# Soft mixture's combination: one strided reduction each for maximum and sum, and the product in quarters

### What does this kernel compute?

```python
logits = (jnp.einsum('tzd,ed->tze', x, phi_w) + phi_b).reshape(t, z, n, p)   # n = 64, p = 32
...
C = jax.nn.softmax(logits, axis=2)
...
Y = jnp.einsum('tznp,npH->tzH', C, Y_tilde)
```

### What was edited?

Each tree becomes one `tensor_reduce` that reads the 64 experts of a slot at a stride of 32 elements. GpSimd's product becomes four instructions of 512 columns, each with its own signal, and TensorE waits for each quarter before it turns it. The waits on the product's semaphore count in quarters.

```diff
-                def fold(dst, rows, op):
-                    width = SL // 2
-                    ch.link(nc.vector.tensor_tensor(tree[:, :], rows[:, 0:width], rows[:, width:SL], op))
-                    while width > 2 * NP:
-                        width //= 2
-                        ch.link(nc.vector.tensor_tensor(tree[:, 0:width], tree[:, 0:width], tree[:, width:2 * width], op))
-                    ch.link(nc.vector.tensor_tensor(dst, tree[:, 0:NP], tree[:, NP:2 * NP], op))
+                def over_experts(dst, rows, op):
+                    ch.link(nc.vector.tensor_reduce(dst, rows.rearrange("p (n q) -> p q n", q=NP), AX.X, op))
...
-                    fold(m[:, n % 2, :], LG[:, n % LOADS, :], ALU.max)
+                    over_experts(m[:, n % 2, :], LG[:, n % LOADS, :], ALU.max)
                     if n >= 2:
-                        dve.wait_ge(s_cw, n - 1)
+                        dve.wait_ge(s_cw, QB4 * (n - 1))
...
-                    fold(r[:, n % 2, :], LC[:, n % 2, :], ALU.add)
+                    over_experts(r[:, n % 2, :], LC[:, n % 2, :], ALU.add)
...
-                    nc.gpsimd.tensor_tensor(CW[:, n % 2, :].rearrange("p (n q) -> p n q", q=NP),
-                                            LC[:, n % 2, :].rearrange("p (n q) -> p n q", q=NP),
-                                            r[:, n % 2, :].unsqueeze(1).to_broadcast([P, NE, NP]), ALU.mult).then_inc(s_cw, 1)
+                    for q in range(QB4):
+                        cols = slice(q * QW, (q + 1) * QW)
+                        nc.gpsimd.tensor_tensor(CW[:, n % 2, cols].rearrange("p (n q) -> p n q", q=NP),
+                                                LC[:, n % 2, cols].rearrange("p (n q) -> p n q", q=NP),
+                                                r[:, n % 2, :].unsqueeze(1).to_broadcast([P, NE // QB4, NP]),
+                                                ALU.mult).then_inc(s_cw, 1)
...
-                    pe.wait_ge(s_cw, n + 1)
                     for q in range(QB4 + 1):
                         if q < QB4:
+                            pe.wait_ge(s_cw, n * QB4 + q + 1)
```

More of the change, by code:

```diff
@@ L2474, in soft_moe_stage @@
             CT = sb("CT", [P, 2, SC, P])
-            tree, m, r = sb("tree", [P, SL // 2]), sb("m", [P, 2, NP]), sb("r", [P, 2, NP])
+            m, r = sb("m", [P, 2, NP]), sb("r", [P, 2, NP])
             outs = [ctx.enter_context(nc.psum_tensor(f"l1c_o{i}", [P, D], F32)) for i in range(2)]
```

### Where does the old version spend its time?

One profiled execution on the slowest core, in us unless ns is written; L12 is line 12 of the kernel. 1 busy time (PEld: TensorE's weight loads), 2 busy tenths in 40 slices (PEclk: granted clock), 3 DMA queues, 4 the chain that ended last, 5 costly groups with the idle time before them and its releaser, 6 DMA issues. The chain is left out here.

```text
span 6139.7 us, 67726 instructions
## 1 busy us (share of the span) xinstructions
PE 5197.4 (85%) x24307; PEld 3082.3 (50%) x24466; DVE 4052.5 (66%) x7089; ACT 2541.7 (41%) x4370; POOL 1340.8 (22%) x795
## 2 busy tenths in 40 slices
PE   5888888897788887897677699999799959999798
PEld 2343333443344445676566334343688824333687
DVE  5666666654566666776899555554676666665787
ACT  3554554552455552232233255545444424455222
POOL 1434344440133332232233100000000022222000
PEclk8999999999999998898788699999899979999899
DMA  1000000000000001114321232321100042341000
GB/s 52 4 4 4 4 4 4 1 1 5 25 4 8 7 1 52 57 74 137 132 78 48 62 72 42 73 39 35 47 1 1 1 83 53 66 76 35 27 1 28
DMA packets 144385, 221.98 MB, mean 36 GB/s; under 512 B 21410, under 2 KB 78196, under 8 KB 139700
## 3 DMA queue, kind: packets, MB, share of 16 engines
q1 hardware_dynamic: 144052, 217.65, 14.0%
HBM read 146.28 MB, written 71.30 MB: 35 GB/s over the span
## 5 line engine op out<-in xcount | busy, mean ns | idle before, releaser
L416 POOL TENSOR_TENSOR l0x_SU<-l0x_SU,l0x_PT 128x1024 f32<-128x1024 f32 x192 | 463.0, 2411 | 344.0 <-ACT l0x_PT L632 343.0
L1423 DVE TENSOR_REDUCE l2x_negm<-l2x_d 128x2 bf16<-128x1024 f32 x256 | 315.0, 1231 | 251.5 <-PE l2x_d L1178 245.1
L1423 DVE TENSOR_REDUCE l3x_negm<-l3x_d 128x2 bf16<-128x1024 f32 x256 | 311.6, 1229 | 169.7 <-PE l3x_d L1175 165.8
L632 ACT ACTIVATE l0x_PT<-l0x_a 128x512 f32<-128x512 f32 x512 | 279.8, 595 | 346.4 <-PE l0x_a L522 343.6
L1291 ACT ACTIVATE l2x_PT<-l2x_a 128x512 f32<-128x512 f32 x512 | 278.0, 595 | 300.5 <-PE l2x_a L1206 251.7
L799 DVE TENSOR_REDUCE l0x_mpart<-l0x_d 128x2 f32<-128x1024 f32 x256 | 305.9, 1218 | 144.9 <-PE l0x_d L492 141.2
L1291 ACT ACTIVATE l3x_PT<-l3x_a 128x512 f32<-128x512 f32 x512 | 278.0, 595 | 229.6 <-PE l3x_a L1206 144.3
L533 PE MATMUL l0x_o<-l0x_PT,l0x_V 128*64 128x512 f32 x1024 | 297.6, 661 | 8.5 <-ACT l0x_OS L638 8.4
L521 PE MATMUL l0x_a<-l0x_QA,l0x_KHI 128*128 128x512 f32 x512 | 243.5, 476 | 63.8 <-ACT l0x_PT L632 63.8
L2589 PE MATMUL l1c_o<-l1f_XS,l1c_CT 128*128 128x256 f32 x1024 | 272.1, 419 | 6.2 <-ACT l1c_CT L2556 6.2
L1088 POOL TENSOR_TENSOR l3x_DG<-ident_b,l3x_negm 128x256 bf16<-128x256 bf16 x256 | 157.1, 619 | 531.1 <-DVE l3x_negm L1423 280.7
(11 more groups left out here) (543 smaller groups left out, 13234.3 us busy)
## 6 DMA issues: line engine op xcount, KB each, us to landing
l1f_logits<-l1a_LR SPq DMA_DIRECT2D x128, 256.0 KB, 2.4
l1c_LG<-l1f_logits SPq DMA_DIRECT2D x32, 1024.0 KB, 4.8
l1b_EW<-in_L_expert_w SPq DMA_DIRECT2D x16, 1024.0 KB, 9.1
l2x_scr<-l2x_KN SPq DMA_DIRECT2D x16, 1024.0 KB, 4.3
l3x_scr<-l3x_KN SPq DMA_DIRECT2D x16, 1024.0 KB, 4.3
l2x_KD<-l2x_scr SPq DMA_DIRECT2D x96, 128.0 KB, 6.5
l2x_QD<-l2x_scr SPq DMA_DIRECT2D x96, 128.0 KB, 9.1
l3x_KD<-l3x_scr SPq DMA_DIRECT2D x96, 128.0 KB, 5.9
```

Source lines behind the costliest of these rows:

```text
L416: nc.gpsimd.tensor_tensor(total, so_far, PT[:, i % NPAIR, :, :], ALU.add).then_inc(s_su, 1)
L632: nc.scalar.activation(PT[:, i % NPAIR, e, :], A.slot(fill)[:, :], ACT.Exp).then_inc(A.emptied, 1)
L1423: nc.vector.tensor_reduce(dst[:, 2 * h:2 * h + 2, 0], out[:, :, :], AX.X, ALU.max, negate=True)\
```

### How long did it take before?

| what | value |
|---|---|
| median of 3 runs | 6138.71 us (6134.18 to 6145.78) |
| profiled execution, its own time | 6141.79 us |
| its span in the profile | 6139.7 us |
| VectorE busy in the span | 4052.5 us (66%) |
| TensorE busy in the span | 5197.4 us (85%) |
| GpSimd busy in the span | 1340.8 us (22%) |
| the stage's VectorE work | first start 2947.8 us, last 3393.4 us |

### What happened to the run time?

Change in run time: -1.0%.

The change makes the kernel faster, by less than forecast: 6074.71 us (median of four, 6068.84 to 6100.62) against 6142.24 us, a ratio of 0.9896 with a 95% interval of 0.9863 to 0.993. That is 67.5 us less where 108 us less were forecast, and 44 us above the forecast time of 6031 us, at the upper end of its range of 6005 to 6075.

The account below looks back on a forecast made before the run. The prediction bounded the stage by the VectorE and GpSimd loop, 4.5 + 2.4 + 2.3 + 0.6 = 9.8 us per tile, with TensorE beside it, and took 10.2 us: 3.4 us times 32, 108 us less, 6031 us, range 6005 to 6075.

Parts of the forecast that it names:

- the new maximum wholly under the product: VectorE's maximum, as a one-operand reduction, was to run entirely during GpSimd's product of about 4.5 us, adding nothing to the loop.
- a reduction of 2048 elements at about 2.3 us: Size of each new VectorE reduction, scaled from 0.68 us for 512 elements and 1.22 us for 1024.
- the term for the sum: VectorE's sum over the experts in the loop, put at 2.3 us per tile instead of its tree.
- the strided read as a way to lose: Reading 64 elements at a stride of 32 halves the reduction's rate: with the stop, 16.5 us per tile, about 6232 us; slower 0.04.
- a stop for the product: Case that the reduction also halts while GpSimd's product runs; with the halved rate 16.5 us per tile, about 6232 us.
- the product at 4.5 us, in quarters of 1.06 us: GpSimd's product in the loop: four instructions near 1.06 us each plus gaps, 4.5 us per tile.
- TensorE the limit beside the loop: TensorE, at 10.4 us per tile at its clock of 0.87, somewhat less with a higher clock, was to become the limit.
- 10.2 us per tile: The tile time the forecast settled on, with TensorE as limit beside the loop; 3.4 us less than 13.57 us.
- the loop's 9.8: New VectorE and GpSimd loop per tile: product 4.5, shift 2.4, sum 2.3, reciprocal and hand-overs 0.6, together 9.8 us.
- the shift still waits for the whole product: VectorE's shift overwrites what the product reads, so it starts after all four quarters, which do not shorten the loop.
- the forecast gain of 108 us: Time saved over the stage's 32 tiles: 3.4 us per tile times 32, 108 us less.

### Why was the prediction right in its mechanism and wrong in its size?

The change acts in one stage, which takes 32 tiles of 128 tokens. Each tile goes round a loop of two engines: GpSimd's product, VectorE's shift (the subtraction of the maximum), VectorE's sum over the experts, its reciprocal, and the next product. "The tile" below is the time from one product's start to the next, and "the stage" the time from VectorE's first maximum to its last output.

The main cause of the outcome: the maximum, as a reduction with one operand, runs beside GpSimd's product instead of standing behind it. The kernel before with that alone took 6050.91 us against 6133.53 us, a ratio of 0.9857, and its stage shrank from 445.6 us by 88.4 us. This is more than the whole change gains (6074.71 us against 6142.24, ratio 0.9896, stage 63.1 us shorter), because its other two parts each cost time: the strided sum about 16 us of stage, the quarters about 10 us.

- The forecast put the new maximum wholly under the product: right. The reduction starts 0.14 us behind the product, takes 3.73 us beside it and ends 1.1 us ahead of it; before, the tree's first step, 1.16 us at its shortest, took 5.44 us and ended 1.1 us behind the product. The Trainium skill, page "SBUF — State Buffer", section "Who interferes with whom", says that a VectorE instruction with two SBUF inputs contends with a GpSimd instruction that reads SBUF, and that `tensor_reduce` on trn2 never does; the trace agrees, with 5.44 us for the first and 3.7 us for the second, the same beside the product (the maximum) as away from it (the sum).
- The forecast sized a reduction of 2048 elements at about 2.3 us: this is the step that failed, in the term for the sum. The size was scaled from reductions that read neighbouring elements, 0.68 us for 512 and 1.22 us for 1024. The change reads at a stride of 32 elements, 128 bytes, and took 3.71 to 3.74 us. With the sum alone of the changed kernel read in a row, as 32 groups of 64 neighbours (it then adds up other elements than it should), the instruction took 2.28 us, the tile fell from 11.55 to 10.10 us and the kernel took 6040.82 us. For the maximum the extra 1.4 us are free, since it still fits under the product; for the sum they lie on the loop. There the tree that it replaces had taken 3.25 us from its start to the reciprocal's, and the reduction takes 3.75, so this half of the change loses: with the sum alone as a strided reduction, and maximum and product as before, the kernel took 6155.22 us, a ratio of 1.0032. The forecast had named the strided read as a way to lose, but gave slower a chance of 0.04 and priced the stride only together with a stop for the product. The Trainium skill, page "SBUF — State Buffer", section "Door 1: The DMA port swizzle (why `[64,N]` ≈ `[32,N]`)", says that SBUF has lines of 16 bytes and that each access that crosses to a new line pays a penalty. That the stride costs, the pair 2.28 and 3.74 us bears out; at which stride the cost begins no run here shows.
- The forecast left the product at 4.5 us, in quarters of 1.06 us: too small by half a microsecond. The quarters take 1.28 us each and 4.97 to 4.99 us together, against 4.50 to 4.55 whole. The 1.06 us was that of another product, with its second operand repeated in another pattern. With the product alone put back to one instruction the tile took 11.14 instead of 11.55 us, and the stage 372.9 instead of 382.5 us; in kernel time, 6069.51 us, the noise hides this.
- The forecast made TensorE the limit beside the loop, at 10.4 us per tile or a little less, and took 10.2 us per tile for it instead of the loop's 9.8: wrong, and the 0.4 us were added for nothing. TensorE needed 9.8 us per tile in the changed kernel, at a mean granted clock of 0.94 where it had been 0.87, and with the sum read in a row 9.2 us at 0.97. Even there, with tiles of 10.10 us, the product waited for the reciprocal. So the quarters' early start of TensorE (1.3 us behind the product's start, not 4.6) bought nothing per tile; at the stage's end, where the last output follows the last reciprocal after 16.4 us instead of 19.4, it gave back about 3 us once.
- The forecast said that the shift still waits for the whole product, so that the quarters do not shorten this loop: right; VectorE idles 1.2 us ahead of the shift until the fourth quarter is done.

The forecast loop of 9.8 us, with the sum at 3.73 and the product at 4.98, is 9.8 + 1.43 + 0.48 = 11.7 us against 11.55 measured. With the sum's read in a row and the rest of the change as it is, the stage is 107.7 us shorter than before, and 44.6 us shorter than with the change; the missing gain is therefore mainly the sum's stride. That 107.7 us equal the forecast gain of 108 us is in part luck: the 0.4 us per tile that the forecast added for TensorE stand in for the 0.5 us that the quarters cost. In kernel time this version gained 92.7 us (6040.82 us against 6133.53).

### What carries over to other kernels?

Try a one-operand reduction in place of a chain of two-operand VectorE steps where GpSimd is at work on SBUF at the same time, and elsewhere size it first: here the same replacement won 88 us of stage beside the product and lost 16 us where no product ran, since there the strided reduction's 3.7 us stood against a tree of 3.25 us. Size a reduction by a row with the same stride, not only by its number of elements. Before cutting an instruction into parts for an earlier start, ask whether the engine that starts earlier is on the loop; here the loop waited for the last part, and the parts together were longer than the whole.

### What did the runs show of the hardware?

A VectorE reduction of 128 x 2048 fp32 into 32 results took 2.28 us read in a row (the sum, away from GpSimd's product) and, in the medians of five runs, 3.71 to 3.75 us at a stride of 128 bytes, for the maximum beside the product and the sum away from it alike: 1.6 times. A VectorE step with two operands and GpSimd's product did not run side by side, and the one that began first ran through: the tree's first step took 5.44 us where it began 0.14 us behind the product and 1.16 us where it began 0.16 us ahead, and the product took 5.4 us there instead of 4.50. A GpSimd product of 2048 elements a partition took 4.50 us, of 512 elements 1.28 us; a line through the two leaves about 0.2 us per instruction that no element accounts for (an estimate from these two sizes). Beside a reduction the whole product took 4.55 instead of 4.50 us. The earlier stage's product of 512 elements took 1.05 us; whether its other pattern of repetition makes the difference was not tried.
